# Attention with channel mix: the order of TensorE's work within a pipeline step

### What is the reference?

```python
xn = layernorm(x)                                   # x: (32, 512, 256)
q, k, v = (einsum('hkd,bsd->bhsk', w, xn) for w in (q_w, k_w, v_w))
attn = softmax(where(causal, einsum('bhqk,bhsk->bhqs', q, k) * scale, -inf))
a = einsum('hdv,bhsv->bsd', o_w, einsum('bhqs,bhsk->bhqk', attn, v))
x_prev = shift xn by one token
xr = mu_r * xn + (1 - mu_r) * x_prev
xk = mu_k * xn + (1 - mu_k) * x_prev
f = sigmoid(xr @ W_r.T) * (square(relu(xk @ W_k.T)) @ W_v.T)
out = x + a + f
```

### What was edited?

In a step that has both, TensorE now does the step's `work` ahead of its `lot`. In the steps that have only one of the two the order is as before; no instruction is added or taken away.

```diff
@@ turn() of @block.tensor
                         scores(b, j + 1, parity)
                     else:
                         scores(b + 1, 0, 1 - parity)
+                    for _ in PE_WORK.get(j, []):
+                        work(n, b)
+                        n += 1
                     for at, (_, end) in enumerate(LOTS):
                         if end - 1 + LAG == j:
                             lot(b, at, parity)
                         if end - 1 + LAG - NS == j:
                             lot(b - 1, at, 1 - parity)
-                    for _ in PE_WORK.get(j, []):
-                        work(n, b)
-                        n += 1
```

### What does the profiler show before the change?

How to read it: one execution, slowest core, us unless ns; L and a number is a source line. 1 busy time by engine, 2 the same in 40 slices (tenths; PEclk the granted TensorE clock), 3 DMA queues, 4 the chain that set the end, 5 groups by cost and what they waited for, 6 DMA issues and landing times.

```text
span 1832.9 us, 39182 instructions
## 1 busy us (share of the span) xinstructions
PE 1715.6 (94%) x13568; PEld 1122.9 (61%) x13568; DVE 1406.4 (77%) x5195; ACT 1124.8 (61%) x1608; POOL 994.1 (54%) x1518
## 2 busy tenths in 40 slices
PE   4899999999999999999999999999999999999986
PEld 3556666666666666666666666666666666666644
DVE  4778788777888777887777878877878777788761
ACT  3466666666666666666666666666666666666642
POOL 6456555556555556545556655555655555655521
PEclk9899999999999999999999999999999999999986
DMA  4322233321233331233332223332123333123300
GB/s 132 83 53 53 71 93 94 94 78 48 68 89 94 93 90 49 63 79 94 94 94 59 60 71 94 93 94 72 48 69 94 94 93 85 49 67 82 82 13 24
DMA packets 68355, 139.70 MB, mean 76 GB/s; under 512 B 7744, under 2 KB 42688, under 8 KB 68160
## 3 DMA queue, kind: packets, MB, share of 16 engines
q1 hardware_dynamic: 65856, 136.15, 28.9%
q10 hardware_dynamic: 2304, 1.05, 0.2%
HBM read 18.61 MB, written 16.78 MB: 19 GB/s over the span
## 4 chain that ended last, share of the span: by engine, by line
PE 85%; DVE 8%; ACT 4%; POOL 1%; issue 1%; DMA 0%; POOLq 0%; ACTq 0%; DVEq 0%
PE bank L585 39%; PE attn L656 16%; PE top L617 13%; PE score L634 10%; DVE top L546 5%; ACT probs L452 4%; PE bank L699 3%; PE bank L681 2%; DVE split_b L482 1%; DVE split_a L478 1%; DVE maxes L546 1%; PE bank L714 1%; POOL rows L316 0%; DMA x_in<-x 0%; POOL q_stack L380 0%
## 5 line engine op out<-in xcount | busy, mean ns | idle before, releaser
L546 DVE CUSTOM_DVE_ANT_0 top<-top,causal 128x512 f32<-128x512 f32 (+3 forms) x2048 | 949.9, 521 | 370.6 <-PE top L617 368.4
L452 ACT ACTIVATE probs<-score 128x1024 f32<-128x1024 f32 x640 | 658.0, 1028 | 432.7 <-PE attn L656 266.9
L355 POOL TENSOR_SCALAR_AFFINE_SELECT probs<-probs 128x256 f32<-128x256 f32 (+1 forms) x896 | 415.2, 478 | 783.7 <-ACT probs L452 779.5
L617 PE MATMUL top<-k_stack,q_stack 63*128 63x512 f32 (+3 forms) x2048 | 358.9, 377 | 12.7 <-DVE maxes L546 7.1
L656 PE MATMUL attn<-probs,v_ones 128*17 128x512 f32 (+3 forms) x4096 | 355.1, 442 | 1.0 <-POOL probs L355 1.0
L634 PE MATMUL score<-q_stack,k_stack 64*128 64x512 f32 (+3 forms) x2048 | 287.8, 330 | 32.0 <-ACT probs L452 31.9
L617 PEld LDWEIGHTS top<-k_stack,q_stack 63*128 63x128 f32 x2048 | 181.6, 186 | 191.5 <-issue 93.5
L546 DVE DVE_READ_ACCUMULATOR2_ANT maxes<- 128x1 f32 x2048 | 289.4, 141 | 0.0
L634 PEld LDWEIGHTS score<-q_stack,k_stack 64*128 64x128 f32 x2048 | 181.3, 188 | 56.1 <-ACT probs L452 32.4
L656 PEld LDWEIGHTS attn<-probs,v_ones 128*17 128x17 f32 x4096 | 81.5, 96 | 137.0 <-issue 77.7
L585 PE MATMUL bank<-xs,w_q 128*128 128x512 f32 x384 | 109.6, 423 | 9.1 <-POOL xs L320 9.1
(11 more groups left out here) (77 smaller groups left out, 2053.3 us busy)
## 6 DMA issues: line engine op xcount, KB each, us to landing
q_stack<-split_a SPq DMA_DIRECT2D x192, 256.0 KB, 4.5
k_stack<-split_b SPq DMA_DIRECT2D x192, 256.0 KB, 6.2
x_in<-x SPq DMA_DIRECT2D x32, 512.0 KB, 3.7
out<-total SPq DMA_DIRECT2D x32, 512.0 KB, 2.9
q_stack<-shifts ACTq DMA_DIRECT2D x128, 8.0 KB
probs<-wq_t SPq DMA_DIRECT2D x1, 256.0 KB, 4.1
probs<-wk_t SPq DMA_DIRECT2D x1, 256.0 KB, 4.3
probs<-wv_t SPq DMA_DIRECT2D x1, 256.0 KB, 4.1
```

What stands on the lines that cost most here:

```text
L355: ins = nc.gpsimd.affine_select(out=view, in_=view, compare_op=ALU.is_ge, fill=0.0, base=0, pattern=[[0, view.shape[1]], [1, P]], channel_ ...
L452: nc.scalar.activation(probs[:, j % NPB, :, :], score[:, :, :], ACT.Exp).then_inc(exp_done, 1)
L546: ins = nc.vector.tensor_tensor_reduce(out=part, in0=part, in1=causal[:, SEQ - keys:SEQ], scale=1.0, scalar=LOWEST, op0=ALU.add, op1=ALU.m ...
L617: ins = nc.tensor.matmul(top[u][:, at:at + keys], qs[rows_of, at_pair, tile * P:(tile + 1) * P], ks[rows_of, at_pair, 0:keys], start=True, ...
```

### What were the times without the change?

| | |
|---|---|
| median of 3 runs | 1828.01 us (1827.47 to 1836.78) |
| profiled execution: own time, span | 1834.64 us, 1832.9 us |
| PE (TensorE matmul) busy | 1715.6 us, 94% |
| PEld (weight load) busy | 1122.9 us, 61% |
| DVE (VectorE) busy | 1406.4 us, 77% |
| ACT (ScalarE) busy | 1124.8 us, 61% |
| POOL (GpSimd) busy | 994.1 us, 54% |
| mean granted TensorE clock | 0.983 of full speed |
| ACT's exponentials (L452) | 640 of 1028 ns, idle before them 432.7 us |

### What was expected?

TensorE, busy 94% of the span, was taken as the bound. Stalls of 6.6 to 7.2 us a batch, cut to 6.2 us for absorption, times 32 batches gave about 197 us more: 2025 us, range 1970 to 2055.

### Did it help?

The kernel now needs 13.6% more time.

| | before | after |
|---|---|---|
| median | 1830.49 us (1827.47 to 1836.78, 4 runs) | 2080.08 us (2076.85 to 2083.78, 4 runs) |
| ratio after / before | | 1.1359, 95% interval 1.1319 to 1.1399 |
| span of the profiled execution | 1832.9 us | 2082.0 us |
| mean granted TensorE clock | 0.983 | 0.972 |

A forecast was written before the change was run, and what follows sets the result against it.

The forecast's parts named there:

- the main mechanism: Value products issued behind a step's projections delay ScalarE's next exponential, leaving TensorE standing ahead of the score products; 5.4 to 6.0 us a batch.
- The price of one such step: Exposed wait between value products and next score products when the projection moves ahead: 2.29 - 1.29, about 0.9 to 1.0 us.
- The 0.2 us of step 15: Here the work moved ahead of the value products is one short transpose, put at another 0.2 us a batch.
- step 0: The maxima's transpose, already waiting for VectorE's draining of its bank, waits 1.0 us longer without value products in front; the exposed exponential is extra.
- the discount for absorption: Existing waits were to absorb some of the summed stalls, taking 6.6 to 7.2 us a batch down to 6.2 us.
- the clock, put at nothing: The prediction names no change of TensorE's granted clock and gives it no term in the sum.
- The way to the other side: Stalls let ScalarE, GpSimd and VectorE run ahead, present waits vanish and later steps close up: near 1815 us; 2% chance of faster.

### Why was the prediction wrong in size?

The forecast was 2025 us with a range to 2055 us, and the kernel took 2080.08 us. The direction and the main mechanism held; the sum came out too small. Two steps of it failed, a discount that nothing earned and the clock, which it put at nothing; two smaller terms were missing too.

**The main cause.** Four `probs` buffers tie each exponential to the value products that read the same buffer four steps back. In steps 0, 3, 5, 10, 13 and 18 of the 20 steps of a batch, TensorE issues these value products in the step just ahead of that exponential. With the projections or transposes behind them, 1.0 to 1.7 us long, TensorE had work while the exponential ran; with the projections in front, TensorE runs from the value products through one set of maxima products (0.3 us) into the score products and stands there, because they overwrite the tile that the exponential still reads. TensorE's waits for the exponential grew from 31.9 us to 175.3 us in the trace. With a fifth buffer the same new order took 1856.89 us instead of 2080.08 us, and those waits were 5.9 us. This shows the cause: of 7.56 us that a batch of 54.49 us loses at full clock, 5.65 us go away with the buffer. (A fifth buffer also helped the old order, which took 1775.45 us with it instead of 1830.58 us; the distance of the two orders is 250 us with four buffers and 81 us with five. Both kernels with five buffers gave up one weight tensor for it, so their outputs are others, with the same work in a batch.)

**The price of one such step was right.** The forecast read it from step 8, the one step of the kernel before with value products and no other work: 2.29 us from its value products to the next score products, against 1.29 us beside the projection in step 10, so 0.9 to 1.0 us. Measured: 0.96, 0.89, 1.15, 0.97 and 0.98 us in steps 3, 5, 10, 13 and 18. The 0.2 us of step 15 measured 0.22 us, and step 0, put at 1.0 us for its bank and 0.9 to 1.0 us for the exponential, lost 1.87 us at full clock. Steps 1, 6, 11 and 16, whose value products free no buffer that the very next exponential needs, were to cost nothing: with the new order in these four alone the kernel took 1829.07 us, ratio 0.9997 (0.9984 to 1.0011).

**The step that failed first: the discount for absorption.** The terms summed to 6.6 to 7.2 us a batch, and the steps that they name did lose 7.0 us. But the forecast then took 6.2 us, since existing waits would absorb some. Next to nothing was absorbed. TensorE's waits for VectorE to drain the key projection were 11.3 us in all before and 11.2 us after, step 8 stayed at 2.68 us from scores to scores (2.67 us after), and the wait for VectorE ahead of the maxima products went from 7.1 to only 5.6 us. A stall of TensorE takes away a later wait only if the engine that is waited for goes on during the stall. Here VectorE was itself waiting for TensorE: 609.6 us for the maxima products after and 368.4 us before. In step 0 this can be read directly: the transpose that needs VectorE's drain begins 2.54 us behind the step's first maxima product in both kernels (943.48 to 946.02 before, 1067.36 to 1069.90 after), so no earlier stall could shorten it. For the other waits the same is argued and not shown. The discount was 0.4 to 1.0 us a batch, 13 to 32 us in 32 batches. The two other slips of the sum are small: 6.2 us times 32 is 198 us and not 197 us, and a steady batch took 54.49 us and not about 57 us, which no term used.

**The second step that failed: the clock, put at nothing.** The forecast had the transpose of the maxima wait 1.0 us longer for its bank, and it does: 1.80 us instead of 0.82 us. (Only in the first batch it was 1.81 us in the kernel before as well, and there too the key projection was slow, 2.35 us.) But behind that stand the granted clock falls to 0.50, or 1.2 GHz, in some batches, and the key projection that follows takes up to 2.93 us instead of 1.66 us. 14 of 29 steady batches were longer than the rest by 1.1 to 2.5 us, in all 20 us. That it hangs on step 0 with its longer stand, and not on the engine's lower busy share, was shown from two sides: with the old order kept in step 0 alone (one run, 2000.99 us) the stand was 0.81 us, TensorE was busy 90% of the steady part, and the key projection took 1.65 to 1.67 us in every batch; with five buffers and the new order TensorE was busy 95%, the stand was 1.80 us, and 12 of 29 batches were slow. Why it strikes these batches and not the others, whose waits are the same, stays open. The Trainium skill says in "TensorE: Matmul & The Clock Gate", What's actually happening, that the clock gate has the two levels of 1.2 and 2.4 GHz and follows the engine's recent activity; the trace agrees with the levels, at 0.50 and 1.00.

**Smaller terms that the sum lacked.** Score products that begin behind a stand take longer to get going: from their start to the next instruction's start it is 0.44 us (1041.72 to 1042.16) and 0.33 us where TensorE ran through (865.85 to 866.18). Steps 1, 4, 6, 11, 14 and 19, which follow the six new stands, are longer by 0.06 to 0.13 us each, nearly 0.6 us a batch; with the 7.0 us of the named steps this makes up the 7.56 us. In step 10 the value products had also covered a wait of the output projection for VectorE: it begins 0.33 us behind the short transpose ahead of it (1037.62 to 1037.95) instead of 0.03 us (918.38 to 918.41), and that step lost 1.15 us. With five buffers this wait shows as 14.0 us in 31 times, 0.45 us a batch.

**The way to the other side** was that the stalls let the other engines run ahead, so that later waits close up. They don't: the engines ran dry ahead of work that TensorE itself had to deliver. The 15 periods at full clock are all at 61.98 to 62.10 us, with no sign of any slack given back.

### What carries over to other kernels?

Ask of every instruction in an in-order queue not only what it waits for but what it releases: the one that frees a buffer for another engine's next long operation belongs in front of the work that can hide this operation, and a step of the old kernel that already has the proposed order gives its price. Don't discount a sum of stalls on the bottleneck engine for "absorption" unless a wait can be named whose engine goes on working in the meantime. When a change lengthens one stand of TensorE, look at the granted clock behind the same stand, and price the work there at half speed too.

### What did the runs show of the hardware that I had not expected?

Behind a stand of 1.80 us, with the short transpose and 0.32 us of idle time after it, the granted clock went to 0.50 in 14 of 29 batches whose instructions and waits were the same; in one of them it stood there from 1007.00 to 1009.90. A stand of 0.82 us in the same place brought it down in none of the 29 of the kernel before. The drop came not in the stand itself but later: in 3 of the 14 around the transpose (1.00 to 1006.50, 0.72 over 1006.50 to 1007.00), in the other 11 when the projection behind it had already run for about a microsecond (1.00 over 1069.90 to 1071.40, 0.72 over 1071.40 to 1071.80, 0.50 behind). So the matmuls that pay are those behind the stand, up to and with the value products, which took 1.91 us instead of 1.06 us there.

The order of row-tiled score products, full-array projections and column-tiled value products had no price that could be measured: four steps of each batch with that order changed moved the time by -0.03% (interval -0.16% to +0.11%), and with five buffers three further steps (3, 13 and 18) took the same in both orders. The number of changes between the kinds was the same in both, so this says nothing on the price of one change.
